# Fourier layer on Trainium2: second transform in four quarters of TensorE, inverse stage written out, one weight array per corner

## What was changed

1. `sums_over_w` takes the blocks of w as its outermost loop and sends the part to an output half of the array and the channel set to a bank (g in place of 2 g + part). `turn_back` reads accordingly.
2. The four weight inputs become two: the program gets the real and imaginary weights of a corner stacked along the first axis, [128, 64, 16, 16] (on the host). A piece is one transfer of 2 MB to 128 partitions. ScalarE issues the four pieces of the first corner; of the second, SyncE issues pieces 0 and 2 and ScalarE 1 and 3, with pieces 2 and 3 behind the same wait as before. The semaphore target for a corner is halved.
3. The two passes over five images are Python loops on SyncE, TensorE, ScalarE and VectorE, and so are GpSimd's 15 passes: the instructions are written out with constant addresses and constant semaphore values.

```diff
--- before.py
+++ after.py
@@ -143,7 +143,7 @@
                            for n in CONST_COLS], axis=1)
 
 
-def fno_layer(nc, x, w1_re, w1_im, w2_re, w2_im, conv_w, conv_b, gn_w, gn_b, const, out):
+def fno_layer(nc, x, w1, w2, conv_w, conv_b, gn_w, gn_b, const, out):
     ctx = ExitStack()
     with ctx:
         def sb(name, shape, dt=F32, stack=ctx):
@@ -277,12 +277,12 @@
 
         m_bank = [ps_slice[:, 0, :], ps_slice[:, 1, :], ps_main[:, 3, :], ps_main[:, 2, :]]
 
-        def load_weights(engine, i, half, piece):
-
-            w = ((w1_re, w1_im), (w2_re, w2_im))[i][half]
+        def load_weights(engine, i, piece):
+
             o = slice(piece * PIECE, (piece + 1) * PIECE)
-            engine.dma_start(weights[i][half * C:(half + 1) * C, o].rearrange("p o k -> p (o k)"),
-                             w[:, o].rearrange("i o x y -> i (o x y)")).then_inc(w_in[i], 16)
+            engine.dma_start(weights[i][:, o].rearrange("p o k -> p (o k)"),
+                             (w1, w2)[i].rearrange("p o x y -> p o (x y)")[:, o].rearrange("p o k -> p (o k)")
+                             ).then_inc(w_in[i], 16)
 
         def quarter(slot, q):
 
@@ -341,10 +341,9 @@
                              .rearrange("p a n -> p (a n)")).then_inc(ring_in[r], 16)
 
             sp.wait_ge(a_sums, B * A_TILES)
-            for piece in range(PIECES):
-                if piece == PIECES // 2:
-                    sp.wait_ge(a_modes, B)
-                load_weights(sp, 1, 0, piece)
+            load_weights(sp, 1, 0)
+            sp.wait_ge(a_modes, B)
+            load_weights(sp, 1, 2)
 
             def keep_mixed(first):
 
@@ -415,7 +414,7 @@
                 next_load(b, TILES - 1)
 
             stores_and_loads(0, True)
-            with sp.Fori(0, 2) as i:
+            for i in range(2):
                 for j in range(1, PHASES + 1):
                     stores_and_loads((i, j), True)
             for j in range(1, PHASES + 1):
@@ -449,11 +448,12 @@
                 if not at_start(b):
                     pe.wait_ge(a_cols, b * COLS)
                 pe.sem_inc(a_begun, 1)
-                for part, (k0, k1) in enumerate(((0, K_LOW), (K_LOW, KH))):
-                    for wb in range(WB):
+                for wb in range(WB):
+                    for part, (k0, k1) in enumerate(((0, K_LOW), (K_LOW, KH))):
+                        to = slice(part * 64, (part + 1) * 64)
                         for g in range(SETS):
                             half = slice(g * 64, (g + 1) * 64)
-                            mm = pe.matmul(ps_main[half, 2 * g + part, 0:(k1 - k0) * SET], dft_w[half, wb, :],
+                            mm = pe.matmul(ps_main[to, g, 0:(k1 - k0) * SET], dft_w[half, wb, :],
                                            sums[half, k0:k1, wb, :], start=(wb == 0), stop=(wb == WB - 1))
                 mm.then_inc(a_modes, 1)
 
@@ -479,7 +479,7 @@
             for slot in range(SLOTS):
                 i, xx = (0, slot) if slot < MX else (1, SLOTS - 1 - slot)
                 if xx == (0, MX - 1)[i]:
-                    pe.wait_ge(w_in[i], 16 * 2 * PIECES)
+                    pe.wait_ge(w_in[i], 16 * PIECES)
                 if slot >= 4:
                     pe.wait_ge(m_even, 2 * (slot - 3))
                     pe.wait_ge(m_odd, 2 * (slot - 3))
@@ -563,7 +563,7 @@
 
             kh_inverse(0, 0)
             image(0, True, False)
-            with pe.Fori(0, 2) as i:
+            for i in range(2):
                 for j in range(1, PHASES + 1):
                     image((i, j), False, False)
             for j in range(1, PHASES + 1):
@@ -600,13 +600,11 @@
                     keep_cols(b)
                 if piece == PIECES - 1:
                     act.wait_ge(a_sums, B * A_TILES // SLOTS_A * SLOTS_A)
-                for half in range(2):
-                    load_weights(act, 0, half, piece)
+                load_weights(act, 0, piece)
             act.wait_ge(a_sums, B * A_TILES)
-            for piece in range(PIECES):
-                if piece == PIECES // 2:
-                    act.wait_ge(a_modes, B)
-                load_weights(act, 1, 1, piece)
+            load_weights(act, 1, 1)
+            act.wait_ge(a_modes, B)
+            load_weights(act, 1, 3)
             keep_cols(B - 1)
 
             for slot in range(SLOTS):
@@ -647,7 +645,7 @@
             for jj in range(JJ):
                 high_parts(0, 0, jj)
             image(0, False)
-            with act.Fori(0, 2) as i:
+            for i in range(2):
                 for j in range(1, PHASES + 1):
                     image((i, j), False)
             for j in range(1, PHASES + 1):
@@ -676,7 +674,7 @@
                 for g in range(SETS):
                     half = slice(g * 64, (g + 1) * 64)
                     for part, (k0, k1) in enumerate(((0, K_LOW), (K_LOW, KH))):
-                        src = ps_main[half, 2 * g + part, 0:(k1 - k0) * SET].rearrange("p (k c) -> p k c", c=SET)
+                        src = ps_main[part * 64:(part + 1) * 64, g, 0:(k1 - k0) * SET].rearrange("p (k c) -> p k c", c=SET)
                         nc.vector.transpose(cols[half, k0:k1, :], src).then_inc(a_cols, 1)
 
             turn(0, range(TURNS))
@@ -760,7 +758,7 @@
             for jj in range(JJ):
                 low_parts(0, 0, jj)
             image(0, True, False)
-            with dve.Fori(0, 2) as i:
+            for i in range(2):
                 for j in range(1, PHASES + 1):
                     image((i, j), False, False)
             for j in range(1, PHASES + 1):
@@ -818,13 +816,12 @@
             pool.sem_inc(permuted, 2)
             for jj in range(JJ):
                 copies(0, 0, jj)
-            with pool.Fori(0, B - 1) as b:
+            for b in range(B - 1):
                 image(b, False)
             image(B - 1, True)
 
 
-_INS = ["x", "L0_conv_w1_re", "L0_conv_w1_im", "L0_conv_w2_re", "L0_conv_w2_im", "L0_conv_conv_w",
-        "L0_conv_conv_b", "L0_conv_gn_w", "L0_conv_gn_b"]
+_INS = ["x", "w1", "w2", "L0_conv_conv_w", "L0_conv_conv_b", "L0_conv_gn_w", "L0_conv_gn_b"]
 
 
 def kernel(**inputs):
@@ -834,7 +831,10 @@
     nc = _bacc.Bacc("TRN2", target_bir_lowering=False, num_devices=1)
     arrays, args = {}, []
     for name in _INS:
-        a = np.ascontiguousarray(inputs[name])
+        if name in inputs:
+            a = np.ascontiguousarray(inputs[name])
+        else:
+            a = np.concatenate([inputs[f"L0_conv_{name}_re"], inputs[f"L0_conv_{name}_im"]])
         arrays[f"in_{name}"] = a
         args.append(nc.dram_tensor(f"in_{name}", a.shape, F32, kind="ExternalInput").ap())
     arrays["in_constants"] = constants()
```

## What the kernel has to compute

```python
x_ft = rfft2(x)
top = einsum('bixy,ioxy->boxy', x_ft[:, :, :16, :16], w1)        # w1 = w1_re + 1j * w1_im
bot = einsum('bixy,ioxy->boxy', x_ft[:, :, 240:, :16], w2)       # w2 = w2_re + 1j * w2_im
out_ft = zeros; out_ft[:, :, :16, :16] = top; out_ft[:, :, 240:, :16] = bot
x_spec = irfft2(out_ft)
h = gelu(x_spec + einsum('oi,bixy->boxy', conv_w, x) + conv_b + x)
g = group_norm(h, 32 groups of 2 channels, eps=1e-5) * gn_w + gn_b
```

## Baseline

| | |
|---|---|
| median of 3 timed runs | 2403.52 us (2369.53 to 2408.87) |
| profiled execution, its own time | 2392.26 us |
| its span, first to last instruction | 2390.4 us |
| mean granted clock of TensorE | 0.935 of 2.4 GHz |
| TensorE, VectorE, ScalarE, GpSimd busy | 83%, 71%, 43%, 28% of the span |
| DMA traffic | 837.84 MB, 350 GB/s over the span |

### Profiler output for the unedited kernel

The page is one execution under the profiler, slowest core; times in us unless marked ns, Lnnn a source line. Parts: engine busy times, 40 slices in busy tenths (PEclk is TensorE's granted clock), DMA queues, the critical chain, the costliest instruction groups (busy, mean ns, idle before and its releaser), DMA issues.

```text
span 2390.4 us, 33974 instructions
## 1 busy us (share of the span) xinstructions
PE 1982.8 (83%) x11844; PEld 1103.6 (46%) x11844; DVE 1694.1 (71%) x2276; ACT 1035.8 (43%) x1285; POOL 669.8 (28%) x306
## 2 busy tenths in 40 slices
PE   6867877777886769988988999899899888999991
PEld 2433333333333635555555555455555545555550
DVE  2433333332433547999989889999999999899995
ACT  0211112111211546655655565565566555565650
POOL 0000000000000023545444445445454444444440
PEclk9999998998998869999998999899999999999996
DMA  9999989999898990999999989899999999999898
GB/s 386 368 347 351 387 326 352 389 362 345 342 387 320 243 338 10 352 350 370 363 330 369 369 365 375 328 380 388 360 391 385 364 351 356 348 406 379 345 402 341
DMA packets 161266, 837.84 MB, mean 350 GB/s; under 512 B 15696, under 2 KB 24784, under 8 KB 94544
## 3 DMA queue, kind: packets, MB, share of 16 engines
q1 hardware_dynamic: 160144, 823.08, 89.8%
q10 hardware_dynamic: 960, 12.58, 2.3%
HBM read 562.97 MB, written 272.63 MB: 350 GB/s over the span
## 4 chain that ended last, share of the span: by engine, by line
DMA 40%; PE 26%; DVE 19%; issue 7%; SPq 4%; ACT 2%; POOL 1%; DVEq 0%; ACTq 0%; POOLq 0%
DMA out<-head 18%; DMA head<-in_x 16%; DVE stats L738 8%; PE ps_main L539 7%; PE ps_extra L442 6%; PE ps_slice L442 5%; PE ps_main L456 5%; DMA out<-tail 5%; DVE row_modes L712 5%; DVE head L716 4%; PE ps_main L543 2%; ACT row_modes L627 1%; DMA head<-in_L_conv_w_im 1%; PE ps_slice L510 1%; DVE tail L716 1%
## 5 line engine op out<-in xcount | busy, mean ns | idle before, releaser
L539 PE MATMUL ps_main<-head,mix 128*128 128x512 f32 x1664 | 891.5, 618 | 76.1 <-DMA head<-in_x 50.2
L543 PE MATMUL ps_main<-idft_w,row_modes 128*128 128x256 f32 x2048 | 844.2, 494 | 0.0
L543 PEld LDWEIGHTS ps_main<-idft_w,row_modes 128*128 128x128 f32 x2048 | 399.2, 195 | 518.2 <-issue 518.2
L639 ACT ACTIVATE head<-ps_main,params 128x1024 f32<-128x1024 f32 x416 | 459.4, 1113 | 404.8 <-PE ps_main L543 402.5
L797 POOL CAST row_modes<-row_modes 32x2048 fp32r<-32x2048 f32 x128 | 268.5, 2098 | 1114.9 <-ACT row_modes L627 1095.6
L738 DVE BATCH_NORM_STATS2 stats<-head 128x6 f32<-128x512 f32 x832 | 512.9, 678 | 36.2 <-ACT head L639 35.9
L801 POOL CAST row_modes<-row_modes 32x2048 fp32r<-32x2048 f32 x128 | 344.7, 2693 | 353.5 <-DVE row_modes L712 349.1
L712 DVE TENSOR_TENSOR row_modes<-ps_slice,row_modes 32x512 fp32r<-32x512 f32 x512 | 352.8, 689 | 25.7 <-ACT row_modes L627 9.3
L627 ACT CAST row_modes<-ps_slice 32x512 fp32r<-32x512 f32 x512 | 309.9, 605 | 98.8 <-PE ps_slice L510 89.4
L669 DVE STREAM_TRANSPOSE head<-ps_slice 128x512 f32<-128x512 f32 x128 | 124.3, 1046 | 317.2 <-PE ps_main L456 178.0
L589 ACT COPY spec<-cols 32x512 f32 (+1 forms) x64 | 69.6, 1087 | 635.5 <-DVE cols L680 634.4
(11 more groups left out here) (46 smaller groups left out, 820.6 us busy)
## 6 DMA issues: line engine op xcount, KB each, us to landing
head<-in_x SPq DMA_DIRECT2D x464, 1024.0 KB, 8.9
out<-head SPq DMA_DIRECT2D x208, 1024.0 KB, 9.5
tail<-in_x SPq DMA_DIRECT2D x48, 1024.0 KB, 8.1
out<-tail SPq DMA_DIRECT2D x48, 1024.0 KB, 9.3
head<-in_L_conv_w_im ACTq DMA_DIRECT2D x8, 1024.0 KB, 16.6
modes<-mixed_modes SPq DMA_DIRECT2D x128, 64.0 KB, 3.7
head<-in_L_conv_w_re ACTq DMA_DIRECT2D x4, 1024.0 KB, 11.1
head<-in_L_conv_w_re SPq DMA_DIRECT2D x4, 1024.0 KB, 20.7
```

Source lines behind the costliest of these rows:

```text
L539: pe.matmul(bank, mix[:], ring[r][:, o:o + BANK], start=True, stop=True, skip_group_check=True)
L543: mm = pe.matmul(bank[:, a * W:(a + 1) * W], rows[sl % 2][:, row, :], idft_w[:], start=False, stop=True, skip_group_check=True)
L639: nc.scalar.activation(ring[r][:, o:o + GRP], ps_main[:, 2 * (g % 2):2 * (g % 2) + 2, :].rearrange("p a n -> p (a n)"), ACT.Gelu, bias=par ...
```

## A guess before measuring

Transfers were taken to pace the first stage; in the inverse stage VectorE and DMA were near their limits. 43 + 13 + 4 + 6.5 + 1 = 67.5 us off 2392.3 gave 2325 us, range 2288 to 2365.

## Timing with the edit

Faster: a run takes 3.7% less time than it did.

The changed kernel takes **2297.61 us** (median of four runs, 2293.8 to 2307.2), the kernel before 2397.97 in the same comparison: ratio **0.9626, 95% interval 0.9531 to 0.972**. It is faster by 3.7%; the forecast was 2325 us, range 2288 to 2365. The profiled execution after has a span of 2298.1 us (2390.4 before), so 92.3 us went.

| | before | after | gained | forecast |
|---|---|---|---|---|
| start of the last second transform | 781.12 | 710.64 | 70.5 | 43 + 13 + 4 |
| from there to the first inverse matmul | 71.9 | 67.7 | 4.2 | 6.5 |
| from there to the end | 1537.4 | 1519.8 | 17.6 | 1 |

What follows compares the result with a forecast made beforehand.

Steps and rivals of the forecast that it cites:

- B: First stage: the quarters don't overlap, or the refill is late for another reason; 2371 us; chance 0.06.
- C: First stage: granted clock halves in steady images, 22.1 us lost each, 2% slower from six on; chance 0.04.
- Rival A: Weight loads stay slow because of 16 KB rows at a 64 KB pitch in HBM; 2348 us; chance 0.18.
- Quarters: First stage: second transform 3.4 us shorter per image, earlier refill nearly closes the DMA gap; 43 us, ends 0 and 51.
- Weights in the first stage: Loads to 128 partitions run at 410 GB/s; three pairs give 13 us (0 to 21), the fourth 4 (0 to 5).
- Tail: End of first stage to fetch: shorter transform, no wait for weights, SyncE starts sooner; 6.5 us, ends 0 and 10.
- Inverse stage written out: Inverse stage: register addresses cost nothing visible and VectorE's slack hides the jump; 1 us, ends 0 and 6.
- the 48 us: Extra gain if each of 15 jumps, GpSimd's too, cost 3.23 us; 2277 us in all; given 0.02.

Runs made afterwards that it cites:

- e5: The changed kernel with each piece of the second corner's weights loaded only to partitions 0 to 63, 1 MB; 2293.39 us, one run.
- e6: The changed kernel with each piece of the second corner's weights loaded only to partitions 32 to 95, 1 MB; 2287.07 us, one run.
- e1: The kernel before with only the second transform in four quarters; 2355.49 us, ratio 0.9843.
- e2: The kernel before with only the weights as one array per corner, loaded to 128 partitions at once; 2368.86 us, ratio 0.991.
- e7: The changed kernel with the second transform's 32 matmuls done twice; 2356.7 us, ratio 0.9868 against the kernel before.
- e8: The changed kernel with the four loads of x put behind all stores, ahead of the fetch; 2302.97 us, ratio 0.9631 against the kernel before.
- e10: The changed kernel with first-stage loops written out and SyncE's order stores, fetch, loads of x; 2278.96 us, ratio 0.9542 against the kernel before.
- e9: The changed kernel with the first stage's loops on SyncE and TensorE written out too; 2287.12 us, ratio 0.9588 against the kernel before.
- e3: The kernel before with only the inverse stage written out, on all five engines; 2368.75 us, ratio 0.9896.
- e12: The kernel before with the inverse stage written out on SyncE only; 2380.7 us, ratio 1.0001.
- e4: The kernel before with only GpSimd's loop over images written out; 2385.83 us, ratio 0.9975.
- e11: The kernel before with the inverse stage written out on TensorE, ScalarE and VectorE only; 2392.73 us, ratio 1.001.

## Looking back

### Why the prediction was right, and where not

The sum was 25 us short (profiled execution 2299.91 us, forecast 2325): by the three marks 10.5 in the first stage and 16.6 in the inverse stage, less 2.3 in the tail. Each part had the forecast's sign. That the range held is in part luck: the inverse stage went past its upper end of 6, and only because the others stayed below the ends of their ranges did the whole come out where all upper ends together had been put, at 2299. Rivals B and C fell at the trace: L456 takes 65.7 us and the clock is 1.00 in steady images. Rival A fell at 432 GB/s, and by e5 and e6 its cause, rows of 16 KB at that pitch in HBM, is excluded too.

**Quarters: 43 forecast, 45 to 49 measured** (49.4 by e1's trace against before; 44.9 by the changed kernel's against e2's; the timed 27 to 48 hold it only at their upper end). The chain of the argument held link by link: transform 3.84 us (the scaling in the prediction gives 3.89 and not the 3.86 it states), refill earlier, no gap in the DMA share, fifth tile after 20.4 us. Between the first tile and the fifth, where I had counted, e1 gives 43.6 us; the term was a little small because a steady image as a whole falls from 44.3 to 40.8 us, 3.5, where I had counted 2.9. e7 shows the mechanism in the other direction.

**Weights in the first stage: 17 forecast (13 and 4), 21 to 25.5 measured** (21.1 by the changed kernel's trace against e1's, 25.5 by e2's against before; timed with all else 13 to 30). The rate and the 10.0 us between two tiles came as forecast; the upper end was 26. What was mis-sized is the price of a load, 4.1 us less each. Tiles around a load started 15.5, 15.7, 16.5 and 14.9 us apart before and 10.0 to 10.4 in e2, so 4.9 to 6.4 less each, 22.0 of the 25.5. The prediction took 9.2 us from the queue's rate, while its own rows 7 had 15.5 - 5.1 = 10.4 for the first pair. (It also speaks of a pause of 15 us: the pause is 11.8, the tiles are 15.5 apart.) The clock behind the pause gave little: the next tile takes 5.1 to 5.4 us, where it took 5.7 to 6.3. Why a pair of 1 MB loads cost more than its share of the rate is open.

**Tail: 6.5 forecast, 4.2 measured.** The transform gave 5.1 in place of 3.7 and the wait for weights went, 2.4. But I forecast the fetch at 780 us, thus 59 us behind the last second transform of 721 us, and it came 61.3 behind: SyncE began its last stores 6.0 us sooner than before, counted from that transform, and they took 1.75 us longer. e8 and e10 show what they stand behind: with the loads of x behind the fetch the section is 4.5 us shorter than in e9; with them behind the stores but ahead of the fetch nothing is gained.

**Inverse stage written out: 1 forecast (0 to 6), measured 25 us (18 to 32) by e3's times, 17.6 in the changed kernel's trace and 12.7 in e3's.** This step failed. It rested on two sentences. "VectorE has some 5 us of slack in 93, more than such a stall" was wrong: an image without a disturbance takes some 91 us, VectorE is busy 87.3 of 91, and the 93 with its 5 us of slack was an average with disturbed images in it. At the one jump TensorE pauses 2.5 to 3.3 us, VectorE then waits 7.5 us for the group's mean and loses 3.3 more at its own jump (e2; 3.0 and 3.0 before, 5.4 and 3.0 in e12), and the image takes 95.6 to 101.3 us in the traces with loops on TensorE and VectorE (before, e1, e2, e4, e12), 90.6 to 92.1 in those without (after, e3, e11). The second sentence compared averages, 93.2 us looped against 93.5 written out, and concluded that a jump costs nothing. Both groups held slow images of 93 to 97 us away from the compute engines' jump; the average of ten hides 4 to 10 us at one. The rule of the Trainium skill that I weighed there ("Runtime: NRT & Kernel Launch", Instruction fetch mechanics), with its preference for full unrolling, pointed the right way by e3's times; the 48 us that I worked out from a row for it were too many, and GpSimd's jumps, 14 of the 15 counted there, gave 0.6% at most (e4).

**What stays open.** The jump at image 7 accounts for 4 to 10 of the 25 us. The rest is in images that are less often late, and TensorE's wait for x, 66 us before and 27 after, goes with it. Over all traces that wait and the length of the stage follow whether SyncE is written out, and pauses of 2 to 4 us by "issue" stand in written-out images too. Yet by the times GpSimd alone (0.9975), SyncE alone (1.0001) and the compute engines alone (1.001) give nothing, together 0.9896. The lower edges of the three intervals, gains of 0.6, 0.3 and 0.3%, would just add up to 1.2%; or two engines must both be free of their loops before the third's wait goes. No run here tells these apart. Between the parts of the change there is no such effect: e1, e2 and e3 give 1.57 + 0.9 + 1.04 = 3.5%, where all give 3.7%.

### What to carry to other kernels

A transfer that meets its buffer late costs what the engine behind the buffer is late, so look in single microseconds for where the DMA share drops, and shorten the work just ahead of that release. Before calling a stall hidden, compare the stalled repetition itself with its undisturbed neighbours, not averages over groups, and take an engine's slack from an undisturbed repetition. A small transfer that the next stage waits for goes into its queue ahead of the large ones.

### What the runs showed of the hardware

- Loads of 1 MB into partitions 0 to 63 and 64 to 127, in flight together on two queues, move 228 GB/s in all. Loads of 2 MB to 128 partitions on the same two queues move 432, loads of 1 MB to 64 partitions 207 in the mean (0 to 63, e5) or 434 (32 to 95, e6). The DMA share reads 1.0 in each: that share does not tell a half rate.
- 32 matmuls of 64 x 64 weights over four quarters take 3.84 us, over two 7.28.
- A backward jump shows on TensorE as 2.5 to 5.5 us "by issue" (3.83 to 3.86 in the changed kernel), and at VectorE as 3.0 + 3.0 to 7.5 + 3.3 us where both jump. TensorE also pauses up to 4.4 us "by issue" in written-out code (e10).
- The same fetch of modes takes 1.9 us alone and 11.2 us behind 4 MB in its queue (e8).
